# A three-layer compressed interaction network on one core: loads and splits of the opening reordered, two turns joined, and nine identity matmuls added ahead of blocks 0 and 1

## The diff under test

EARLY_LOADS goes from 3 to 5, the loads of the remaining chunks of the layer-1 weights are issued later, and three of those chunks are split ahead of block 0's products where one was; three others are split between the layer-1 products of iteration 1 where they were split ahead of them. The first half of block 0's x_rep is loaded once x_pairs of block 0 has landed, and the second half behind x_pairs of block 1. ScalarE issues one of the four groups of block 0's hid_rep. y_relu and y_fold have two buffers each. In iterations with a layer 0 the turn of layer 2 is done directly ahead of the turn of layer 0. TensorE multiplies the identity with itself nine times once x_pairs of block 0, and of block 1, has landed; nothing reads the product.

```diff
@@ -69,8 +69,9 @@
...
 PREP_TILES = 5
-EARLY_LOADS, AHEAD_LOADS = 3, 3
+EARLY_LOADS, AHEAD_LOADS = 5, 3
 FIRST = 4
+BUSY = 9
 Q_PARTS = 4
@@ -135,8 +136,8 @@
...
         acc_copy = sb("acc_copy", [128, CG, 2 * LAYER])
-        y_relu = sb("y_relu", [128, CG, LAYER])
-        y_fold = sb("y_fold", [128, LAYER])
+        y_relu = sb("y_relu", [128, 2, CG, LAYER])
+        y_fold = sb("y_fold", [128, 2, LAYER])
         hid = [sb(f"hid{n}", [HALF, COLS]) for n in (1, 2)]
@@ -221,13 +222,11 @@
...
             if i == "start":
-                return list(range(split_until[0])) + w1[:1]
+                return list(range(split_until[0])) + w1[:3]
             if (i, layer) == (0, 0):
-                return w1[1:4]
-            if (i, layer) == (1, 0):
-                return w1[4:]
-            if (i, layer) == (1, 1) and q >= GROUPS // 2:
-                return w2[q // 2 - 2:q // 2 - 1]
+                return w1[3:4]
+            if (i, layer) == (1, 1):
+                return (w1[3 + q // 2:4 + q // 2] if q else []) + (w2[q // 2 - 2:q // 2 - 1] if q >= GROUPS // 2 else [])
             if (i, layer) == (2, 1):
@@ -298,6 +297,15 @@
...
             return x_rows[parity // 2:duos, :, :][duo, at:at + n, :]
+
+        def hid_parts(n, g):
+
+            parts = []
+            for rows, first, maps in ((slice(0, MAIN), 0, HID_MAIN), (slice(MAIN, PAIRS), HID_MAIN, 1)):
+                at = g * HID_IN + first
+                parts.append((hid_rep[n][rows, g, :],
+                              hid[n][at:at + maps, :].unsqueeze(1).to_broadcast([maps, FLD_IN, COLS])))
+            return parts
@@ -346,20 +354,17 @@
...
                 sp.dma_start(*part).then_inc(pairs_loaded, 16)
-            for half in range(FLD_HALVES):
-                load_x_rep(0, 0, half)
+            sp.wait_ge(pairs_loaded, 16 * PAIR_DMAS)
+            load_x_rep(0, 0, 0)
             sp.wait_ge(prep_added, 2)
...
-            def load_hid(n):
-                for g in range(HID_OUT):
-                    for rows, first, maps in ((slice(0, MAIN), 0, HID_MAIN), (slice(MAIN, PAIRS), HID_MAIN, 1)):
-                        at = g * HID_IN + first
-                        sp.dma_start(hid_rep[n][rows, g, :],
-                                     hid[n][at:at + maps, :].unsqueeze(1).to_broadcast([maps, FLD_IN, COLS])
-                                     ).then_inc(hid_loaded[n][g // HID_PART], 16)
+            def load_hid(n, groups=range(HID_OUT)):
+                for g in groups:
+                    for part in hid_parts(n, g):
+                        sp.dma_start(*part).then_inc(hid_loaded[n][g // HID_PART], 16)
@@ -377,6 +382,8 @@
...
                     load_pairs(duo, 1 + parity)
+                if not whole and i == 0:
+                    load_x_rep(0, 0, 1)
                 if not whole and 0 < i < blocks and l2 is None:
@@ -387,7 +394,7 @@
...
                         sp.wait_ge(products_made, l1.group + GROUPS)
-                    load_hid(0)
+                    load_hid(0, (0, 2, 3) if not whole and i == 0 else range(HID_OUT))
                     for half in range(FLD_HALVES) if l2 is not None else ():
@@ -485,13 +492,16 @@
...
             load_weights(EARLY_LOADS)
-            split_heads(*split_after("start"))
+            *before_store, before_pairs, behind_pairs = split_after("start")
+            split_heads(*before_store)
             act.wait_ge(first_gathered[0], GATHERS)
...
                 act.dma_start(*part).then_inc(first_stored[0], 16)
+            split_heads(before_pairs)
             act.wait_ge(first_stored[0], STORES)
...
                 act.dma_start(*part).then_inc(pairs_loaded, 16)
+            split_heads(behind_pairs)
             act.wait_ge(first_gathered[1], GATHERS)
@@ -517,8 +527,8 @@
...
                     act.wait_ge(y_summed, (at.slot - (isinstance(at.slot, int) and at.slot > vector_slots[1])) * 16)
-                above_zero(act, y_turned, at.slot)
-                act.activation(y_relu[:, :, :], acc_copy[:, :, 0:LAYER], ACT.Relu).then_inc(y_relued, 1)
+                above_zero(act, y_turned, at.slot - 1)
+                act.activation(y_relu[:, at.parity, :, :], acc_copy[:, :, 0:LAYER], ACT.Relu).then_inc(y_relued, 1)
@@ -572,15 +582,16 @@
...
                     copy_turned(*before)
+                    act.wait_ge(hid_copied[0], 1)
+                    for part in hid_parts(0, 1):
+                        act.dma_start(*part).then_inc(hid_loaded[0][0], 16)
                     make_heads(*l0, 0)
...
                     before = None
-                    split_heads(*split_after(i, 0, 0))
+                    load_weights(split_until[1])
                 elif l0:
...
                     make_heads(*l0, 1)
-                    if odd is None and i == 0:
-                        load_weights(split_until[1])
                     split_heads(*(split_after(i, 0, 0) if odd is None else ()))
@@ -603,8 +614,9 @@
...
                     make_heads(*first, q)
-                if before:
+                if before and (before[0] < 2 or not l0):
                     copy_turned(*before)
+                    before = None
                 split_heads(*split_now(6))
@@ -614,6 +626,8 @@
...
                     make_heads(*second, q)
+                if l0 and before:
+                    copy_turned(*before)
                 if l0 and first:
@@ -718,8 +732,9 @@
...
                 dve.wait_ge(y_relued, at.slot + 1)
-                above_zero(dve, y_turned, at.slot)
-                dve.tensor_tensor(y_fold[:, first:LAYER], y_relu[:, 0, first:LAYER], y_relu[:, 1, first:LAYER],
+                above_zero(dve, y_turned, at.slot - 1)
+                dve.tensor_tensor(y_fold[:, at.parity, first:LAYER], y_relu[:, at.parity, 0, first:LAYER],
+                                  y_relu[:, at.parity, 1, first:LAYER],
                                   ALU.add).then_inc(y_folded, 1)
@@ -801,13 +816,19 @@
...
                     for c in range(CG):
-                        nc.tensor.transpose(dims(hid_ps[0:HALF, layer, 0:COLS], c), y_relu[:, c, 0:HALF],
+                        nc.tensor.transpose(dims(hid_ps[0:HALF, layer, 0:COLS], c), y_relu[:, at.parity, c, 0:HALF],
                                             ident[:, :])
...
                     last = nc.tensor.matmul(z_ps[0:HALF, at.parity, n * BLOCK:(n + 1) * BLOCK],
-                                            y_fold[:, first:first + HALF], sum16[:, :], start=True, stop=True)
+                                            y_fold[:, at.parity, first:first + HALF], sum16[:, :], start=True, stop=True)
                 last.then_inc(y_turned, 1)
+
+            def keep_busy(b):
+
+                pe.wait_ge(pairs_loaded, (b + 1) * 16 * PAIR_DMAS)
+                for _ in range(BUSY):
+                    nc.tensor.matmul(hid_ps[:, 1, 0:128], ident[:, :], ident[:, :], start=True, stop=True)
@@ -816,17 +837,22 @@
...
                     before = None
+                if odd is None and i < 2:
+                    keep_busy(i)
                 if l0:
...
                     accumulate(*first, 1)
-                if l0 and before:
+                if l0 and before and before[0] < 2:
                     turn(*before)
+                    before = None
                 for q in (range(2, 5) if l0 else range(4)) if first else ():
...
                 if before and not l0:
+                    turn(*before)
+                if l0 and before:
                     turn(*before)
```

## The computation

```python
for i, (W, bias) in enumerate(params):                    # three layers of 200 maps
    x = jnp.einsum('bhd,bmd->bhmd', h, inputs).reshape(B, -1, D)
    y = jax.nn.relu(jnp.einsum('oi,bid->bod', W, x) + bias[None, :, None])
    if i != n_layers - 1:
        h, direct = jnp.split(y, 2, axis=1)               # 100 maps go on, 100 go out
    else:
        direct = y
    outs.append(direct)
z = jnp.concatenate(outs, axis=1).sum(-1)
h = jnp.concatenate([z, dense_ctx], axis=1)
h = jnp.maximum(h @ W_top1 + b_top1, 0.0)
h = jnp.maximum(h @ W_top2 + b_top2, 0.0)
y = h @ W_top3
```

## Baseline

| | before |
|---|---|
| median of 3 runs | 2840.8 us (2840.06 to 2840.89) |
| the profiled execution: its own time, its span | 2838.04 us, 2836.3 us |
| TensorE matmul busy | 2779.4 us (98%) |
| VectorE busy | 2637.2 us (93%) |
| ScalarE busy | 1499.7 us (53%) |
| GpSimd busy | 852.3 us (30%) |
| mean share of DMA engines, 30 to 40 us / 500 to 1000 us | 1.00 / 0.39 |
| TensorE idle ahead of L791 for VectorE's tails, 0 to 150 us | 43.2 us, longest 29.3 us |

### Profiler output for the unedited kernel

How to read it: one execution, slowest core, us unless ns; L and a number is a source line. 1 busy time by engine, 2 the same in 40 slices (tenths; PEclk the granted TensorE clock), 3 DMA queues, 4 the chain that set the end, 5 groups by cost and what they waited for, 6 DMA issues and landing times.

```text
span 2836.3 us, 53976 instructions
## 1 busy us (share of the span) xinstructions
PE 2779.4 (98%) x18996; PEld 2761.7 (97%) x18996; DVE 2637.2 (93%) x1945; ACT 1499.7 (53%) x1880; POOL 852.3 (30%) x698
## 2 busy tenths in 40 slices
PE   4899999999999999999999999999999999999999
PEld 3899999999999999999999999999999999999997
DVE  5999999999999999999999999999999999999994
ACT  3555555555555555555555555555555555555553
POOL 4332332332333333323323323323323323323100
PEclk9999999999999999999999999999999999999999
DMA  7333433433433433333334334334334334334320
GB/s 194 95 76 76 101 86 76 102 83 80 99 84 82 97 84 84 95 81 88 94 80 91 91 78 95 89 76 97 89 75 100 88 75 102 85 78 101 90 64 18
DMA packets 286069, 249.65 MB, mean 88 GB/s; under 512 B 31247, under 2 KB 284527, under 8 KB 285938
## 3 DMA queue, kind: packets, MB, share of 16 engines
q1 hardware_dynamic: 209604, 196.12, 25.1%
q0 software_dynamic: 65616, 45.43, 12.2%
q10 hardware_dynamic: 10820, 7.75, 1.0%
HBM read 140.74 MB, written 4.20 MB: 51 GB/s over the span
## 4 chain that ended last, share of the span: by engine, by line
PE 94%; DVE 2%; DMA 2%; POOL 1%; issue 1%; SPq 0%; ACT 0%; ACTq 0%; DVEq 0%; POOLq 0%
PE acc L791 62%; PE acc L793 29%; PE z_ps L808 1%; POOL gathered L423 1%; PE hid_ps L804 1%; DVE product L699 1%; DVE tails L704 1%; DMA acc_copy<-acc_copy 1%; PE acc L851 0%; DMA x_pairs<-x_rows 0%; DMA gathered<-in_table,rows_all 0%; SPq L360 0%; DVE weights L659 0%; PE hid_ps L874 0%; DMA x_rows<-gathered 0%
## 5 line engine op out<-in xcount | busy, mean ns | idle before, releaser
L791 PE MATMUL acc<-weights,heads 126*128 126x400 f32 (+1 forms) x9088 | 2705.2, 365 | 47.9 <-DVE tails L704 47.9
L793 PE MATMUL acc<-weights,tails 126*128 126x200 f32 (+1 forms) x9088 | 2323.1, 256 | 0.0
L507 ACT ACTIVATE heads<-product 126x1024 fp32r<-126x1024 f32 (+2 forms) x1152 | 1201.8, 1048 | 1079.1 <-PE acc L793 572.0
L791 PEld LDWEIGHTS acc<-weights,heads 126*128 126x128 f32 (+1 forms) x9088 | 1715.3, 189 | 50.5 <-issue 35.8
L793 PEld LDWEIGHTS acc<-weights,tails 126*128 126x128 f32 (+1 forms) x9088 | 1742.6, 192 | 0.0
L704 DVE TENSOR_TENSOR tails<-product,heads 126x1024 fp32r<-126x1024 f32 (+2 forms) x1152 | 1348.5, 1203 | 1.7 <-ACT heads L507 1.7
L699 DVE TENSOR_TENSOR product<-hid_rep,x_rep 126x2048 f32<-126x2048 f32 x510 | 1167.2, 2289 | 110.8 <-PE acc L793 80.6
L431 POOL DMA_DIRECT2D acc_copy<-acc_copy x189 | 236.3, 1250 | 1730.7 <-ACT acc_copy L513 1728.6
L423 POOL DMA_INDIRECT gathered<-in_table,rows_all x320 | 504.7, 1577 | 100.9 <-issue 96.9
L521 ACT ACTIVATE y_relu<-acc_copy 128x400 f32<-128x400 f32 x192 | 102.3, 533 | 212.5 <-DMA acc_copy<-acc_copy 209.8
L513 ACT ACTIVATE acc_copy<-acc 128x800 f32<-128x800 f32 x192 | 158.6, 826 | 11.7 <-PE acc L793 9.6
(11 more groups left out here) (23 smaller groups left out, 78.3 us busy)
## 6 DMA issues: line engine op xcount, KB each, us to landing
x_rep<-x_rows SPq DMA_DIRECT2D x512, 120.0 KB
hid_rep<-hid SPq DMA_DIRECT2D x512, 120.0 KB
x_pairs<-x_rows SPq DMA_DIRECT2D x191, 280.0 KB
acc_copy<-acc_copy POOLq DMA_DIRECT2D x189, 200.0 KB
hid_rep<-hid SPq DMA_DIRECT2D x512, 5.0 KB
x_pairs<-x_rows SPq DMA_DIRECT2D x63, 120.0 KB
raw_weights<-in_w ACTq DMA_DIRECT2D x12, 500.0 KB, 8.5
gathered<-in_table,rows_all POOLq DMA_INDIRECT x320, 4.5
```

What stands on the lines that cost most here:

```text
L507: act.activation(heads[0:rows, ring % HEADS_RING, 0:tiles, :], product[0:rows, ring % PRODUCT_RING, 0:tiles, :], ACT.Copy).then_inc(heads_ ...
L791: nc.tensor.matmul(acc[:, at.parity, c, 0:2 * LAYER], dims(heads[0:rows, ring % HEADS_RING, k, :], c), w, start=(q == 0 and k == 0), stop= ...
L793: last = nc.tensor.matmul(acc[:, at.parity, c, LAYER:2 * LAYER], dims(tails[0:rows, ring % PRODUCT_RING, k, :], c), w[:, 0:LAYER], start=F ...
```

## Expected

From about 140 us on TensorE never idles, so savings were expected only in the opening and in TensorE's own time per iteration: 2840.8 - 8 - 5 = about 2828 us, range 2819 to 2836 us.

## On the chip

Run time stayed within half a per cent, down by 0.14%.

| | median | runs | lowest to highest |
|---|---|---|---|
| before | 2840.43 us | 20 | 2837.03 to 2843.87 |
| after | 2836.53 us | 20 | 2832.96 to 2840.32 |

The ratio is 0.9986, with a 95% interval of 0.9980 to 0.9993: 3.9 us faster, between 2.0 and 5.7 us. The forecast was 12.4 us.

What follows compares the result with a forecast made beforehand.

Steps and rivals of the forecast that it cites:

- the opening's 8 us: Opening: about 4 us net from block 1's start and the moved splits, plus VectorE's waits for relu and hid_rep removed.
- Block 1 would start some 5 us earlier: Opening: weight chunks moved to the front or deferred, x_rep behind the pairs; block 1 starts some 5 us earlier.
- Three splits moved between the layer-1 products give back 3.3 us: Iteration 1: three splits between layer-1 products give back about 3.3 us, because VectorE paces it.
- The 4 us net: Opening: about 4 us net expected from block 1's earlier start and the moved splits together.
- VectorE's waits of 2.23 us for relu and 2.10 us for hid_rep would go, 4.3 us: Opening: the earlier start and lighter queues should remove VectorE's waits of 2.23 us and 2.10 us.
- The identity matmuls would bring nothing more: Opening: they take the slow clock off real matmuls, up to 2 us a block; nothing more counted, since operands set most.
- Joining saves one restart of 0.08 us in each of about 61 iterations, 5 us: Loop: first matmul piece behind a turn takes 0.28 against 0.20 us; joining two turns saves one restart, about 5 us.
- The sum: Whole kernel: 2840.8 - 8 (opening) - 5 (loop) = about 2828 us.

Runs made afterwards that it cites:

- The opening alone: Changed kernel with turns apart and one buffer each; only loads, splits, hid_rep by two engines and identity matmuls differ from the kernel before: 2838.48 against 2840.44 us, ratio 0.9994.

## Looking back

### Why the prediction was wrong

The change made the kernel 3.9 us faster (ratio 0.9986, 0.9980 to 0.9993), in the direction that was forecast and by a third of the size. The main cause of the measured gain is the joining of the turns: with them alone, and the two buffers that they need, the kernel took 2837.9 us against 2842.5 (ratio 0.9981, 0.9972 to 0.9990), and with all of the change but the joining 2841.7 against 2842.5 (1.0000, 0.9991 to 1.0008). The opening alone took 2838.5 us against 2840.4, for the kernel before as run beside it (0.9994, 0.9985 to 1.0003), which is not clear of zero. So by the times it is the opening's 8 us that failed, for with the opening alone the kernel was between 4.3 us faster and 0.9 us slower; the 5 us forecast for the joining lie within its interval of 2.8 to 8.0 us. The joining alone and the opening alone don't add up to the whole, 1.7 and 5.4 us against 3.9, but within the intervals they can.

- **Block 1 would start some 5 us earlier.** It started 3.7 us earlier, at 42.69 us instead of 46.42. Its x_pairs took 6.98 us on the chain instead of 11.35, but SyncE issued them 0.6 us later, from 28.70 us instead of 28.06, behind the first half of x_rep.
- **Three splits moved between the layer-1 products give back 3.3 us.** Right in kind and nearly in size. Block 0's first layer-1 product started 6.35 us earlier (43.51 instead of 49.86 us) and block 2's first product 3.63 us earlier (66.72 instead of 70.35). The 2.7 us between the two are VectorE's splits, about 1.1, 1.1 and 0.5 us. The 4 us net that were forecast for this part and the one before it measured 3.63 us.
- **VectorE's waits of 2.23 us for relu and 2.10 us for hid_rep would go, 4.3 us.** This is the step that failed in the opening. The wait for relu went, but in the same iteration a new one of 2.23 us came: chunk 9 of the weights is split ahead of chunk 8, ScalarE stood 1.84 us for its load, and VectorE's wait counts splits, so it stood until the later chunk 8 was done too. The wait for hid_rep (the operand of the next layer's products) grew from 2.10 to 2.86 us, since the loads start with TensorE's turn, and the turn stands behind a group whose tails VectorE made only after that new wait. So the two waits took 5.1 us where they had taken 4.3, and of the 3.63 us of lead 2.87 were left, where 8 were forecast. ScalarE copies the accumulator at the end of each layer of a block; the sixth of these copies, at 128.38 us in the kernel before, came 2.87 us early. With chunks 8 and 9 in order, and nothing else changed, the new wait was gone and that copy came 4.57 us early. The time, 2837.7 us against 2842.5 (0.9980, 0.9971 to 0.9989), is not clear of that of the whole change, so what the order is worth in the end isn't shown.
- **The identity matmuls would bring nothing more.** The times don't speak against it, though their intervals leave room for some 3 us. They do bring the full clock forward: in the kernel before, block 1's matmuls took 0.58 us until 50.9 us, in the changed kernel only the first three were slow, at 0.70, 0.59 and 0.49 us. The Trainium skill says in "TensorE: Matmul & The Clock Gate", in the part on the clock gate ("What's actually happening"), that "the default state is throttled, and activity releases the throttle"; the trace agrees, with a granted clock of 1.00 from 45 to 50 us (2.4 GHz) with the identity matmuls ahead and 0.73 without, a mixture of the two levels. But TensorE then waited for VectorE, and without them the kernel's ratio was 0.9984 (0.9976 to 0.9993), which can't be told from 0.9986. The one trace without them lost 2 us more in iteration 1, where TensorE stood 4.42 us and then had a granted clock of 0.66 from 64 to 69 us, where it was 1.00 with them; whether the identity matmuls made that difference is open.
- **Joining saves one restart of 0.08 us in each of about 61 iterations, 5 us.** The restart went, but the transposes behind the layer-2 matmuls took 0.26 us instead of 0.22, so that TensorE gained 0.041 us an iteration, 2.5 us in all. By this count the step was half as large as forecast; that the kernel with the joined turns alone gained 5.4 us (2.8 to 8.0), close to the 5 us forecast, is luck as far as the traces show, for they have no 0.08 us. A part of the rest may lie in iteration 3, where an accumulator's halves are summed late: with the joined turns alone TensorE no longer stood 3.51 us for that ahead of the layer-2 turn, but 1.79 us behind it. But the trace of the whole change still stood 3.37 us there and won only 0.15 us, and the opening alone, with the turns apart, won 2.07 us there, as its granted clock stayed at 1.00 behind the stop where it was 0.60 in the kernel before.
- **The sum.** The traces give 2.9 us for the opening, by the sixth copy of the accumulator, and 2.5 us for TensorE's time in the turns. That is 5.4 us, inside the measured interval of 2.0 to 5.7 us, and above its middle. How much of the opening's lead is kept to the end stays open, as neither time with the turns apart (1.7 us for the opening alone, and a ratio of 1.0000 with the two buffers as well) is clear of zero: the loop alone makes larger differences, for the copies of two executions of the unchanged kernel (2838.04 and 2841.72 us) part by 4.2 us between 157 and 2767 us.

### What to carry to other kernels

When chunks are counted by one semaphore and named by their number, they should be made in the order of the numbers: one made early lets its reader wait for the ones left out, here 2.23 us on the engine that paced the stretch. A wait that a change takes away is worth something only if nothing of the same length stands behind it on the pacing engine, so walk that engine's program order with the new loads' landing times before counting it. And before a difference of a few us is read out of two traces of a long loop, take a second trace of the unchanged kernel; milestones such as the copies here show at which point two executions part.

### What the runs showed of the hardware

- In a loop whose TensorE is busy without a gap in one trace, another execution of the same code and those of the changed kernels have short stalls of ScalarE, at some of them of VectorE too, up to 3.1 us each, with no releaser in the program. Between 200 and 2700 us the seven other traces have two to seven distances of over 1 us between the starts of successive heads matmuls, where 0.29 us is usual; the first trace of the kernel before has none.
- Two transposes of a turn take 0.22 us directly behind the accumulating matmuls, and 0.26 us behind four z matmuls.
- Nine identity matmuls (two rows each in the profile, 4.2 us in all ahead of each block, 0.43 us a row on average) were followed by three slow heads matmuls of block 1 before the full clock came; without them there were nine.
- The clock behind a stop of TensorE differed between executions. In iteration 3 the granted clock was 0.60 from 140 to 144 us behind a stop of 3.51 us in the kernel before, with 19 matmuls, and 1.00 behind one of 3.01 us with the opening alone, with 30; in the second trace of the kernel before it was 0.66 behind a stop of 3.01 us as well. By these counts the lower clock cost some 1.5 us, an estimate: 11 matmuls at 4 us for 30.
